# The first layer's way in, written out: statistics of the second half ahead of the split of the first, stores counted by batch

## The chip, the cores and the metric

One core of one Trainium2 chip runs the whole program. The metric is device time in microseconds (us) of one execution. The core has five engines that run their own instruction lists side by side and meet at semaphores: TensorE (PE: matrix products, with PEld for its weight loads), VectorE (DVE), ScalarE (ACT), GpSimd (POOL) and SyncE (SP, which here only issues DMAs). An engine works its list in order, so whatever stands behind a waiting instruction waits too.

## What is computed

Input x has 4 batches of 1024 tokens of 128 values in float32. Four branches follow each other, each of the form `x = x + layernorm(branch(layernorm(x)))`:

```
x = x + LN(causal attention, 16 heads of 8 (LN(x)) @ Wo.T)      # first layer, attention
x = x + LN(shared expert + top 2 of 16 experts + residual)       # first layer, experts
x = x + LN(attention, 16 heads of 8, with biases)                # second layer, attention
x = x + LN(three blocks of quantised weights with low-rank parts) # second layer, feed-forward
```

The change touches the start of the first line alone: the first layernorm of x, the products with Wq, Wk and Wv, and the way in which queries and keys reach the attention.

## The kernel before

The 4096 tokens are 32 tiles of 128, and the way in goes through them in two rounds of 16 tiles (`ROUNDS = 2`, `RT = 16`), that is two batches to a round. Within a round the columns go in four chunks of 512 (`CH = 4`).

One round runs so:

- VectorE reads the 16 tiles for their statistics (`moments`: one instruction a tile, L923), works out the reciprocal root in a chain of some twenty tiny instructions (L928 to L951), and normalises the first 8 tiles into `xn` (L960). ScalarE normalises the other 8 (L677), once the chain is done.
- TensorE transposes the 16 tiles (L1234). ScalarE copies the transposes to `xT` (L692). For each chunk TensorE forms queries, keys and values (L1414 to L1417).
- ScalarE evacuates each chunk: queries and keys go to `qk` in float32 and as the first bf16 part to `parts` (L761, L762), values to `Vs` (L697).
- Queries and keys are needed as sums of three bf16 parts. VectorE's `split` subtracts the first part from `qk` (L1007) and casts the remainder to the second part (L1010), and GpSimd subtracts again for the third (L545), chunk by chunk.
- SyncE stores a batch's parts to DRAM scratch, two DMAs to a batch (`store_parts`, L400), when its third parts are done.

`xn`, `xT`, `qk`, `parts` and the statistics' small tiles exist once and are used by both rounds. On ScalarE, VectorE, TensorE and SyncE the two rounds are one loop over `it` (`Fori`), so on each engine all work of round 0 stands ahead of all work of round 1. Before its first evacuation of a round ScalarE waits until all stores of the round before are counted in, on one semaphore, `spA.stored`.

SyncE's list is: stores of round 0; `load_first`, which waits for those stores and then issues 48 loads for the first four head pairs (L422, L424; twelve to a pair); stores of round 1; three loads of expert weights (L492 to L494); then the attention's own DMAs, of which the first carries the transposed row maxima of pair 0 (`load_maxima`, L433).

The attention begins on TensorE with maxima of pairs 0 and 1 (score products at L1290 into PSUM, masks at L1270), which VectorE reduces (L1032). Low-rank weight products stand among them. Then the maxima of pair 0 are transposed (L1300), copied by ScalarE (L705) and sent by SyncE to where the score products read them. From the first of those products (L1322) on, the attention runs in its steady order.

Of the kernel before, what the change touches and what calls it, by code (L numbers as in the profile page):

```python
# [21 lines left out]
ALU = mybir.AluOpType  # L22
# [4 lines left out]
B, T, D = 4, 1024, 128  # L27
H, DH = 16, 8
NT = B * T // P
ROUNDS = 2  # L30
RT = NT // ROUNDS
CH, CW = 4, 512
RB = B // ROUNDS
# [45 lines left out]
def stack_kernel(nc, A, out):  # L79
    ctx = ExitStack()  # L80
    with ctx:
        def sb(name, shape, dt=fp32):
            return ctx.enter_context(nc.sbuf_tensor(name, shape, dt))
# [3 lines left out]
        def signal(name, per_round=1, credit=0):  # L87
            s = Signal(ctx.enter_context(nc.semaphore(name)), per_round, credit)
            signals.append(s)
            return s  # L90
# [37 lines left out]
        msum, mdif, m2, v1, var, rstd, nmr = (  # L128
            sb(n, [P, RT]) for n in ("msum", "mdif", "m2", "v1", "var", "rstd", "nmr"))
# [5 lines left out]
        parts = sb("parts", [P, 3, 2, CH * CW], bf16)  # L135
# [76 lines left out]
        HALF = RT // 2  # L212
# [18 lines left out]
        nA, tA = Norm("nA"), Turn("tA")  # L231
# [8 lines left out]
                s.stored = signal(f"{name}_stored", 2 * stores * 16, 16)  # L240

        spA = Split("spA", RB)

        TURN = 2
        LOADS = 4 * len(QPARTS)
# [56 lines left out]
        at1 = Attention("at1", True, scr[0], ctxT[0], rden[0])  # L302
        at2 = Attention("at2", False, scr[1], ctxT[1], rden[1])
# [14 lines left out]
        pj1 = Project("pj1", False, (flat[0], flat[1]), spare[:, 0:CH * CW], None)  # L318
# [30 lines left out]
        spB = Split("spB", RB * H)  # L349
        pj2 = Project("pj2", True, (spare[:, 0:CH * CW], spare[:, CH * CW:2 * CH * CW]), flat[2], b_out)  # L350
# [23 lines left out]
        xr = lambda it, j, n=1: x[:, bass.ds(it * RT + j, n), :]  # L374
        xn_tile = lambda j: xn[:, j, :]
# [8 lines left out]
        def _(sp):  # L384
# [10 lines left out]
            def store_parts(sp, it, bb):  # L395

                sp.wait_ge(spA.third.handle, spA.third.at(it, 2 * (bb + 1)))
                for side in range(2):
                    dst = scr[0][side][bass.ds((it * RB + bb) * H, H)].rearrange("h d j t -> (h d) j t")
                    sp.dma_start(dst, parts[:, :, side, bb * T:(bb + 1) * T]).then_inc(spA.stored.handle, 16)  # L400

            def store_shuffled(sp, it):

# [10 lines left out]
            def load_pair(sp, at, it, u):  # L414
                p = it * RING + u
                sp.wait_ge(at.t_ready.handle, at.t_ready.at(p, (1 - RING) * at.n_blocks))
                row = 0
                for k_part, n in enumerate(QPARTS):
                    for a in range(2):
                        r = HP * a + row  # L420
                        q = at.scr[0][bass.ds(p * 2 + a, 1), :, 0:n].rearrange("h d j t -> (h d) j t")
                        sp.dma_start(Qop[u][r:r + DH * n, :], q).then_inc(at.loaded[u].handle, 16)  # L422
                        k = at.scr[1][bass.ds(p * 2 + a, 1), :, k_part].rearrange("h d t -> (h d) t")
                        sp.dma_start(Kop[u][r:r + DH * n, :], k.unsqueeze(1).to_broadcast([DH, n, T]))\  # L424
                            .then_inc(at.loaded[u].handle, 16)
                    row += DH * n
# [6 lines left out]
                    sp.dma_start(Qop[u][HP * a + HR:HP * a + HR + 3, :].rearrange("j (t i) -> j t i", i=P), src)\  # L433
                        .then_inc(at.mrow_ready.handle, 16)

            def load_first(sp, at, parts_stored):

                sp.wait_ge(parts_stored.handle, parts_stored.at(1, 0))
                sp.wait_ge(ring_zeroed.handle, 2 * RING + 2)
                for u in range(RING):  # L440
                    load_pair(sp, at, 0, u)
# [23 lines left out]
                    for side in range(2):  # L465
                        project_load(sp, pj, at, it, u, side)

            def attention_dma(sp, at, parts_stored, pj):
                sp.wait_ge(parts_stored.handle, parts_stored.at(ROUNDS, 0))
                load_maxima(sp, at, 0, 0, 0)  # L470
                first = PAIRS // 2 + RING + 1
                for p in range(PAIRS):
                    it, u = divmod(p, RING)
                    if p + 1 < PAIRS:
                        load_maxima(sp, at, p + 1, (u + 1) % RING, (u + 1) % 2)
                    if p + RING < PAIRS:
                        load_pair(sp, at, it + 1, u)
                    if p == first:
                        denominators_stored(sp, at, 0)
                    if first <= p < first + 2 * CH:  # L480
                        project_load(sp, pj, at, 0, *divmod(p - first, 2))
                sp.wait_ge(at.pv_done.handle, at.pv_done.at(PAIRS - 1, TB))
                sp.wait_ge(pj.ctx.handle, pj.ctx.at(1, 0))
                project_load_all(sp, pj, at, 1)

            with sp.Fori(0, ROUNDS - 1) as it:
                for bb in range(RB):
                    store_parts(sp, it, bb)
            load_first(sp, at1, spA.stored)
            for bb in range(RB):  # L490
                store_parts(sp, ROUNDS - 1, bb)
            sp.dma_start(wg[:], A["L0_ffn_experts_wg"].rearrange("e d i -> d e i")).then_inc(experts_in.handle, 16)  # L492
            sp.dma_start(wu[:], A["L0_ffn_experts_wu"].rearrange("e d i -> d e i")).then_inc(experts_in.handle, 16)
            sp.dma_start(wd[:], A["L0_ffn_experts_wd"].rearrange("(q e) i d -> (e i) q d", e=2)).then_inc(experts_in.handle, 16)  # L494
            attention_dma(sp, at1, spA.stored, pj1)

            for it in range(ROUNDS - 1):
                store_shuffled(sp, it)
            load_first(sp, at2, spB.stored)
            store_shuffled(sp, ROUNDS - 1)  # L500
            attention_dma(sp, at2, spB.stored, pj2)
            ov = out.rearrange("b (t p) d -> p (b t) d", p=P)

            def store_out(sp, it):
# [151 lines left out]
        def _(act):  # L656
# [15 lines left out]
            def norm(act, nm, it, src, dst):  # L672

                act.wait_ge(nm.chain.handle, nm.chain.at(it + 1, 0))
                act.activation(bears_act[:], eps_col[:], ACT.Copy)  # L675
                for j in range(HALF, RT):
                    act.activation(dst(j), src(j), ACT.Identity, scale=rstd[:, j:j + 1], bias=nmr[:, j:j + 1])\  # L677
                        .then_inc(nm.done[1].handle, 1)
# [10 lines left out]
            def turn_copy(act, tn, it):  # L689
                for u in range(CH):  # L690
                    act.wait_ge(tn.turned.handle, tn.turned.at(it, u + 1))
                    act.activation(xT[:, cols(u)], bank[2 + u], ACT.Copy).then_inc(tn.ready.handle, 1)  # L692

            def values_copy(act, it, u, src, sem):

                dst = Vs[:, bass.ds(it * (RB * H // 2) + u // 2 * (H // 2), H // 2), :, u % 2 * 4:u % 2 * 4 + 4, :]
                act.activation(dst.rearrange("k q a t d -> k (q a) t d"),  # L697
                               src.rearrange("k (t h d) -> k h t d", t=4, d=DH), ACT.Copy)\
                    .then_inc(sem.handle, 1)
# [50 lines left out]


            act.wait_ge(const_made.handle, 1)
            with act.Fori(0, ROUNDS) as it:
                norm(act, nA, it, lambda j: xr(it, j), xn_tile)
                turn_copy(act, tA, it)
                act.wait_ge(spA.stored.handle, spA.stored.at(it, 0))
                for u in range(CH):
                    act.wait_ge(a_proj.handle, a_proj.at(it, u + 1))
                    o = 0 if u % 2 == 0 else 3
                    for side, s in ((0, SCALE), (1, 1.0)):  # L760
                        act.activation(qk[:, side, cols(u)], bank[o + side], ACT.Copy, scale=s)  # L761
                        last = act.activation(parts[:, 0, side, cols(u)], bank[o + side], ACT.Copy, scale=s)  # L762
                    last.then_inc(a_first.handle, 1)
                    values_copy(act, it, u, bank[o + 2], a_evac)

            act.wait_ge(ffn_t_done.handle, 1)
            act.activation(flbT[:, 0:4, :], bank[0][0:R, :], ACT.Copy).then_inc(ffn_t_copied.handle, 1)
# [115 lines left out]
        def _(dve):  # L883
# [71 lines left out]
            def norm(dve, nm, it, src, dst, ready=None, alone=False):  # L955

                for _ in moments(dve, nm, it, src, ready):
                    pass
                for j in range(RT if alone else HALF):
                    dve.tensor_scalar(dst(j), src(j), rstd[:, j:j + 1], nmr[:, j:j + 1], ALU.mult, ALU.add)\  # L960
                        .then_inc(nm.done[j // HALF].handle, 1)
# [109 lines left out]


            dve.wait_ge(const_made.handle, 1)
            with dve.Fori(0, ROUNDS) as it:
                def come(u):
                    if u == 0:
                        dve.wait_ge(x_in.handle, x_in.at(it, 16))
                        dve.memset(v1[:], 0.0)

                norm(dve, nA, it, lambda j: xr(it, j), xn_tile, come)  # L1080
                split(dve, spA, it, a_first)
            def enter_first(dve, pj, nm):

# [95 lines left out]
            for it, work in enumerate((enter_second, leave_first)):  # L1179
                beside = Beside(work(dve))  # L1180
                n = 0
                for u in range(CH):
                    for q in range(EP + 1):
                        s = n % 2
# [468 lines left out]
```

## Time and profile before

| | us |
|---|---|
| median of 3 runs (1694.73 to 1694.83) | 1694.78 |
| the profiled execution | 1692.04 |
| its span, first to last instruction | 1690.2 |
| TensorE busy in the span | 1459.6 (86%) |
| VectorE busy | 1351.2 (80%) |
| ScalarE busy | 1152.6 (68%) |
| GpSimd busy | 319.6 (19%) |
| mean granted clock of TensorE, as a share of 2.4 GHz | 0.927 |

Times within a profile count from the first instruction. A row of the timeline has the start, the duration, the engine (`PE`, `DVE`, `ACT`, `POOL`; `SPq` is SyncE issuing a DMA), the line of the kernel, the operation with what it writes and reads, and how many instructions are merged in it (`x8`); where the engine stood idle before, the idle time and who ended it follow in brackets. Instructions of one engine can overlap a little.

### The profile page before, as it was taken

How to read it: one execution, taken by the hardware profiler on the slowest of the kernel's cores; microseconds unless marked ns; L12 is line 12 of the kernel's file. 1: busy time of each engine (PE TensorE's matmuls, PEld its weight loads, DVE VectorE, ACT ScalarE, POOL GpSimd, SP SyncE). 2: the span in 40 equal slices, each digit the busy share in tenths (PEclk: the TensorE clock that was granted, in tenths of full speed). 3: DMA queues.
4: the chain of work that ended last, by engine and by line, in shares of the span. 5: the costliest groups of instructions: out<-in, count | busy, mean ns of one | idle time of the engine just before them, and what ended most of it. 6: DMA issues, size and time to landing. Idle time of an engine off the chain costs nothing. (4 is left out here: it accounts for less than half of the span.)

```text
span 1690.2 us, 37195 instructions
## 1 busy us (share of the span) xinstructions
PE 1459.6 (86%) x14376; PEld 600.2 (36%) x14376; DVE 1351.2 (80%) x2077; ACT 1152.6 (68%) x2334; POOL 319.6 (19%) x676
## 2 busy tenths in 40 slices
PE   3469999999999799999566999999999999997465
PEld 2235555555555444344221222222222222233332
DVE  3757888888888555674767999999999999966866
ACT  3417888888887434344232999999999999985243
POOL 4411222222222200010220112112211211220100
PEclk9759999999999699999865999999999999999777
DMA  4341111111121200000433101101111111101000
GB/s 99 107 118 31 39 40 39 38 37 38 55 58 29 56 1 1 1 1 14 68 62 45 25 25 34 27 25 30 31 25 27 40 45 37 29 8 52 25 0 25
DMA packets 103316, 62.91 MB, mean 37 GB/s; under 512 B 73408, under 2 KB 79632, under 8 KB 103152
## 3 DMA queue, kind: packets, MB, share of 16 engines
q1 hardware_dynamic: 91760, 52.73, 12.2%
q0 software_dynamic: 9808, 6.66, 2.0%
q8 instruction: 113, 1.85, 0.4%
q10 hardware_dynamic: 1584, 1.26, 0.3%
q14 instruction: 51, 0.42, 0.1%
HBM read 39.84 MB, written 19.92 MB: 35 GB/s over the span
## 5 line engine op out<-in xcount | busy, mean ns | idle before, releaser
L1032 DVE TENSOR_REDUCE negm<-wide 128x1 f32<-128x1024 f32 (+3 forms) x896 | 942.1, 1105 | 108.5 <-PE wide L1270 81.4
L717 ACT ACTIVATE Pr<-bank 128x512 f32<-128x512 f32 (+3 forms) x1792 | 893.7, 552 | 120.6 <-PE bank L1270 56.1
L1344 PE MATMUL bank<-Pr,Vop 128*32 128x256 f32 (+1 forms) x6912 | 549.6, 378 | 26.9 <-ACT cst L725 26.3
L1290 PE MATMUL wide<-Kop,Qop 48*128 48x512 bf16 (+3 forms) x1792 | 527.1, 374 | 45.4 <-DVE negm L1032 38.2
L1322 PE MATMUL bank<-Qop,Kop 51*128 51x512 bf16 (+3 forms) x1984 | 537.1, 344 | 13.2 <-issue 6.9
L1322 PEld LDWEIGHTS bank<-Qop,Kop 51*128 51x128 bf16 x1984 | 138.8, 93 | 337.0 <-ACT Pr L717 259.8
L1344 PEld LDWEIGHTS bank<-Pr,Vop 128*32 128x32 f32 x6912 | 142.6, 108 | 262.8 <-ACT Pr L717 122.4
L591 POOL DMA_DIRECT2D ctxT<-cst x256 | 139.6, 559 | 158.6 <-ACT cst L725 157.4
L1290 PEld LDWEIGHTS wide<-Kop,Qop 48*128 48x128 bf16 x1792 | 118.7, 94 | 90.5 <-DVE negm L1032 64.6
L561 POOL TENSOR_TENSOR mp<-negm,nought 128x16 bf16<-128x16 f32 x64 | 13.8, 215 | 722.9 <-DVE negm L1032 722.9
L1270 PE MATMUL bank<-corner,corner_eye 64*128 64x64 bf16 x1024 | 110.1, 191 | 0.0
L1270 PE MATMUL wide<-corner,corner_eye 64*128 64x64 bf16 x1024 | 109.9, 193 | 0.0
L1270 PEld LDWEIGHTS bank<-corner,corner_eye 64*128 64x128 bf16 x1024 | 92.0, 97 | 15.6 <-issue 2.1
L1270 PEld LDWEIGHTS wide<-corner,corner_eye 64*128 64x128 bf16 x1024 | 91.1, 98 | 13.9 <-issue 3.6
L837 ACT ACTIVATE Pr<-bank 128x512 f32<-128x512 f32 (+1 forms) x36 | 21.5, 597 | 71.1 <-PE wide L1526 62.2
L1538 PE MATMUL bank<-Pr,wd 128*128 128x512 f32 x128 | 66.7, 603 | 2.9 <-DVE Pr L1192 2.9
L1234 PE MATMUL wide<-ident,xn 128*128 128x128 f32 x96 | 19.3, 377 | 57.8 <-DVE xn L960 57.8
L837 ACT ACTIVATE Pr<-wide 128x512 f32<-128x512 f32 (+1 forms) x36 | 21.5, 597 | 69.6 <-PE wide L1526 63.6
L545 POOL TENSOR_TENSOR parts<-qk,parts 128x1024 bf16<-128x1024 f32 x16 | 37.7, 2355 | 145.3 <-DVE parts L1010 145.3
L705 ACT ACTIVATE mst<-bank 48x128 bf16<-48x128 f32 x64 | 17.0, 266 | 55.4 <-PE bank L1300 54.2
L675 ACT ACTIVATE bears_act<-eps_col 128x1 f32<-128x1 f32 x8 | 1.6, 203 | 78.0 <-DVE nmr L951 78.0
L1190 DVE TENSOR_TENSOR Pr<-Pr,bank 128x512 f32<-128x512 f32 x32 | 22.0, 688 | 39.7 <-ACT Pr L837 39.6
(260 smaller groups left out, 1407.8 us busy)
## 6 DMA issues: line engine op xcount, KB each, us to landing
ctxT<-cst POOLq DMA_DIRECT2D x256, 18.0 KB, 2.1
scr_0q<-parts SPq DMA_DIRECT2D x4, 768.0 KB, 3.9
scr_0k<-parts SPq DMA_DIRECT2D x4, 768.0 KB, 5.3
Qop<-scr_0q SPq DMA_DIRECT2D x64, 48.0 KB
Kop<-scr_0k SPq DMA_DIRECT2D x64, 48.0 KB
parts<-ctxT SPq DMA_DIRECT2D x12, 256.0 KB, 3.4
parts<-rden SPq DMA_DIRECT2D x12, 256.0 KB, 3.6
scr_1q<-parts SPq DMA_DIRECT2D x64, 48.0 KB, 2.2
```

What stands on the lines that cost most here:

```text
L545: pool.tensor_tensor(parts[:, 2, :, c], qk[:, :, c], parts[:, 1, :, c], ALU.subtract).then_inc(sp_.third.handle, 1)
L591: pool.dma_start(dst, cst[p % 2][32 * k:32 * k + DH + 1, :].rearrange("r (j i) -> r j i", i=P))\
L717: act.activation(by_head(Pr[kt % 4])[:, a, c:c + n], at.bank[e][:, 0:n], ACT.Exp)\
L837: act.activation(sil[n % 2][0:rows, :], bank[3 * (n % 2)][0:rows, :], ACT.Silu).then_inc(e_sil.handle, 1)
L1032: dve.tensor_reduce(negm[u % 2][:, heads[0]:heads[-1] + 1, qt], src, AX.X, ALU.max, negate=True)\
L1190: dve.tensor_tensor(h1[s], sil[s], up, ALU.mult).then_inc(e_h1.handle, 1)
L1234: return pe.transpose(dst, src, ident[:])
L1270: last = pe.matmul(out[:, g * HP:(g + 1) * HP], corner_eye[rows, kind, g, :], corner[rows, kind, :], start=False, stop=g == 1)
L1290: last = pe.matmul(w[:, 0:m], Qop[u][rows, tok(qt)], Kop[u][rows, c:c + m], start=True, stop=not diag)
L1322: last = pe.matmul(at.bank[e][:, c:c + n[par]], Kop[u][rows, tok(kt)], q, start=True, stop=not diag)
L1344: last = pe.matmul(pv[32 * k:32 * k + 32, lo * P:hi * P], Vop[u][:, kt, a, :], by_head(Pr[kt % 4])[:, a, c:c + (hi - lo) * P], start=kt == ...
L1538: pe.matmul(bank[6], wd[:, q - 1, :] if q else swd[:], h2[n % 2][0:rows, :], start=q == 0, stop=q == EP).then_inc(e_down.handle, 1)
```

## The change

The loops over the two rounds on SyncE's stores, ScalarE and VectorE are written out. On VectorE the statistics and the eight normalised tiles of both rounds now stand ahead of both splits; between the reads of round 1's tiles and its chain a wait for TensorE's transposes of round 0 is put in, since `rstd` and `xn` are used again. ScalarE's order stays norm, copy of transposes, evacuation, round by round; but its wait for the stores of round 0 is taken apart: each batch has a semaphore of its own (`a_half`), and in round 1 chunk 0 waits for batch 0 and chunk 2 for batch 1. SyncE waits for both where it waited for the one. TensorE's loop, GpSimd's list and the second layer are as they were. The core of the diff:

```diff
+        a_half = [signal(f"a_half{bb}", 2 * 16) for bb in range(RB)]
...
-                    sp.dma_start(dst, parts[:, :, side, bb * T:(bb + 1) * T]).then_inc(spA.stored.handle, 16)
+                    sp.dma_start(dst, parts[:, :, side, bb * T:(bb + 1) * T]).then_inc(a_half[bb].handle, 16)
...
+            def parts_stored(sp, at, rounds):
+
+                if at is at1:
+                    for s in a_half:
+                        sp.wait_ge(s.handle, s.at(rounds, 0))
+                else:
+                    sp.wait_ge(spB.stored.handle, spB.stored.at(rounds, 0))
...
-            with act.Fori(0, ROUNDS) as it:
-                norm(act, nA, it, lambda j: xr(it, j), xn_tile)
-                turn_copy(act, tA, it)
-                act.wait_ge(spA.stored.handle, spA.stored.at(it, 0))
+            def evacuate(act, it):
+
                 for u in range(CH):
                     act.wait_ge(a_proj.handle, a_proj.at(it, u + 1))
+                    if it and u % 2 == 0:
+                        act.wait_ge(a_half[u // 2].handle, a_half[u // 2].at(it, 0))
...
+            norm(act, nA, 0, lambda j: xr(0, j), xn_tile)
+            turn_copy(act, tA, 0)
+            evacuate(act, 0)
+            norm(act, nA, 1, lambda j: xr(1, j), xn_tile)
+            turn_copy(act, tA, 1)
+            evacuate(act, 1)
...
-            with dve.Fori(0, ROUNDS) as it:
+            for it in range(ROUNDS):
                 def come(u):
                     if u == 0:
                         dve.wait_ge(x_in.handle, x_in.at(it, 16))
                         dve.memset(v1[:], 0.0)
 
-                norm(dve, nA, it, lambda j: xr(it, j), xn_tile, come)
+                for i, _ in enumerate(moments(dve, nA, it, lambda j: xr(it, j), come)):
+                    if it and i == CH - 1:
+                        dve.wait_ge(tA.turned.handle, tA.turned.at(0, CH))
+                for j in range(HALF):
+                    dve.tensor_scalar(xn_tile(j), xr(it, j), rstd[:, j:j + 1], nmr[:, j:j + 1], ALU.mult, ALU.add)\
+                        .then_inc(nA.done[0].handle, 1)
+            for it in range(ROUNDS):
                 split(dve, spA, it, a_first)
```

## Rows read from the trace of the kernel before

**Rows 1.** Busy time by stage: us, busy us of each engine (instructions), PEclk, DMA share, GB/s.

```profile
121.80:600.00 478.20, 447.11 (x6641) 242.65 (x6642) 377.93 (x553) 365.14 (x847) 113.81 (x294) 0.96 0.15 41
```

**Rows 2.** Timeline of VectorE: statistics, tiles and splits of both rounds, first maxima.

```profile
39.39 1.23 DVE L1007 TENSOR_TENSOR qk<-qk,parts 128x1024 f32<-128x1024 f32 x1 [8.43 <-ACT parts L762]
...
41.94 2.77 DVE L1007 TENSOR_TENSOR qk<-qk,parts 128x1024 f32<-128x1024 f32 x1 [0.59 <-ACT parts L762]
...
52.71 0.07 DVE L1078 MEMSET v<- 128x16 f32 x1
52.90 2.98 DVE L923 BATCH_NORM_STATS2 st<-x 128x6 f32 x15
...
59.41 2.14 DVE L960 TENSOR_SCALAR xn<-x,rstd,nmr 128x128 f32 x8
...
70.04 1.22 DVE L1007 TENSOR_TENSOR qk<-qk,parts 128x1024 f32<-128x1024 f32 x1 [8.49 <-ACT parts L762]
...
83.26 2.34 DVE L1032 TENSOR_REDUCE negm<-wide 128x1 f32<-128x1024 f32 x2
```

**Rows 3.** Timeline of ScalarE: end of round 0, tiles and evacuation of round 1.

```profile
47.35 0.63 ACT L697 ACTIVATE Vs<-wide 128x512 f32 x1
59.41 0.20 ACT L675 ACTIVATE bears_act<-eps_col 128x1 f32<-128x1 f32 x1 [11.43 <-DVE nmr L951]
59.53 3.19 ACT L677 ACTIVATE xn<-x,nmr,rstd 128x128 f32 x8
...
67.95 0.60 ACT L761 ACTIVATE qk<-bank 128x512 f32<-128x512 f32 x1 [2.89 <-PE wide L1417]
...
73.47 0.60 ACT L761 ACTIVATE qk<-bank 128x512 f32<-128x512 f32 x1 [0.42 <-PE wide L1417]
```

**Rows 4.** Timeline of TensorE: transposes, a last chunk's products, first maxima.

```profile
29.99 3.85 PE L1234 MATMUL wide<-ident,xn 128*128 128x128 f32 x16 [6.18 <-DVE xn L960]
...
42.61 1.02 PE L1414 MATMUL wide<-xT,WT 128*128 128x512 f32 x2
...
44.33 1.05 PE L1417 MATMUL wide<-WT,xT 128*128 128x128 f32 x8
...
60.58 3.85 PE L1234 MATMUL wide<-ident,xn 128*128 128x128 f32 x16 [15.19 <-DVE xn L960]
...
78.69 0.61 PE L1290 MATMUL wide<-Kop,Qop 48*128 48x512 bf16 x4 [2.65 <-ACT Vs L697]
```

**Rows 5.** Timeline of SyncE's issues: first store, first load, pair 0's last, maxima.

```profile
48.58 0.60 SPq L400 DMA_DIRECT2D scr_0q<-parts  x1
...
60.80 0.40 SPq L422 DMA_DIRECT2D Qop<-scr_0q  x1
...
67.34 0.29 SPq L424 DMA_DIRECT2D Kop<-scr_0k  x1
...
118.57 1.69 SPq L433 DMA_DIRECT2D Qop<-mst  x2
```

**Rows 6.** Busy time in short windows (columns as in rows 1).

```profile
22.00:23.00 1.00, 1.00 (x6) 1.00 (x7) 0.97 (x6) 0.01 (x1) 0.00 (x0) 1.00 0.00 0
...
48.00:49.00 1.00, 0.00 (x0) 0.00 (x0) 1.00 (x1) 0.00 (x0) 0.55 (x1) 0.93 0.00 0
...
54.00:55.00 1.00, 0.00 (x0) 0.00 (x0) 1.00 (x6) 0.00 (x0) 0.96 (x1) 0.50 0.01 2
...
65.00:66.00 1.00, 1.00 (x3) 0.41 (x2) 0.00 (x0) 0.06 (x1) 0.00 (x0) 0.54 0.15 49
...
68.80:69.20 0.40, 0.40 (x2) 0.19 (x1) 0.00 (x0) 0.40 (x2) 0.00 (x0) 1.00 0.05 15
...
104.00:105.00 1.00, 1.00 (x4) 0.77 (x4) 0.00 (x0) 0.00 (x0) 0.00 (x0) 0.50 0.73 172
```

**Rows 7.** Busy time at the start of attention, two windows (columns as in rows 1).

```profile
126.00:132.00 6.00, 6.00 (x59) 2.56 (x57) 3.47 (x4) 3.04 (x7) 0.00 (x0) 0.60 0.00 0
...
138.00:150.00 12.00, 11.34 (x176) 5.94 (x170) 9.92 (x11) 10.05 (x24) 3.41 (x9) 1.00 0.17 41
```

More of the change, by code:

```diff
@@ L434, in load_maxima, with load_first @@
                         .then_inc(at.mrow_ready.handle, 16)
-            def load_first(sp, at, parts_stored):
-                sp.wait_ge(parts_stored.handle, parts_stored.at(1, 0))
+            def parts_stored(sp, at, rounds):
[4 more added lines that the diff above has]
+                    sp.wait_ge(spB.stored.handle, spB.stored.at(rounds, 0))
+            def load_first(sp, at):
+                parts_stored(sp, at, 1)
                 sp.wait_ge(ring_zeroed.handle, 2 * RING + 2)
@@ L466, in project_load_all, with attention_dma @@
                         project_load(sp, pj, at, it, u, side)
-            def attention_dma(sp, at, parts_stored, pj):
-                sp.wait_ge(parts_stored.handle, parts_stored.at(ROUNDS, 0))
+            def attention_dma(sp, at, pj):
+                parts_stored(sp, at, ROUNDS)
                 load_maxima(sp, at, 0, 0, 0)
@@ L484, in attention_dma @@
                 project_load_all(sp, pj, at, 1)
[L486 to L489, printed above, removed]
+            for bb in range(RB):
+                store_parts(sp, 0, bb)
+            load_first(sp, at1)
             for bb in range(RB):
@@ L494, in _ @@
             sp.dma_start(wd[:], A["L0_ffn_experts_wd"].rearrange("(q e) i d -> (e i) q d", e=2)).then_inc(experts_in.handle, 16)
-            attention_dma(sp, at1, spA.stored, pj1)
+            attention_dma(sp, at1, pj1)
             for it in range(ROUNDS - 1):
                 store_shuffled(sp, it)
-            load_first(sp, at2, spB.stored)
+            load_first(sp, at2)
             store_shuffled(sp, ROUNDS - 1)
-            attention_dma(sp, at2, spB.stored, pj2)
+            attention_dma(sp, at2, pj2)
             ov = out.rearrange("b (t p) d -> p (b t) d", p=P)
```

## The prediction

> **What bounds the kernel now.** I read the windows by stage first. From 121.8 us on TensorE works nearly all of the time, 447 of 478 us up to 600 [rows 1], and nothing in the diff touches that stage: the change can only move the point at which it begins. So the next view is the timeline of the first 122 us, engine by engine, looking at each row for the idle time ahead of it and who ended it. VectorE (DVE) stands idle for 8.43 us from 30.96 until ScalarE (ACT) hands it the first chunk at 39.39 [rows 2]. Then it splits round 0, ending about 52.7, and only then begins round 1's statistics (52.71) and normalising (59.41, 8 tiles in 2.14, so to 61.55) [rows 2]. ACT ended its last evacuation of round 0 at 47.35 + 0.63 = 47.98 and waits 11.43 us for those statistics [rows 3]; TensorE waits 15.19 us for the normalised tiles [rows 4]. Round 1 is therefore started by VectorE's order of work, with two engines waiting and an earlier hole of the same length unused. The split of round 1 runs from 70.04 until the first maximum of attention at 83.26 [rows 2]. TensorE had filled the first maxima banks from 78.69 [rows 4], 4.6 us before, so this maximum waited for VectorE. That is the path: statistics of round 1, ACT's tiles, transposes, projections, evacuation, split, maxima, first scores.
>
> **The moved statistics (VectorE).** The moved piece takes 61.55 - 52.71 = 8.84 us. It now starts at 39.39 - 8.43 = 30.96. Its input, the second half of x, is there: the DMA engines are silent by 22 to 23 [rows 6]. After its 16 reads it waits for TensorE's transposes of round 0, which end at 29.99 + 3.85 = 33.84 [rows 4]; the reads, the first 3.2 us of the piece (52.90 + 2.98 - 52.71), end about 34.1, so that added wait should be empty. Queued behind it on VectorE is the whole split of round 0, and behind that the stores and every load. The piece ends at 30.96 + 8.84 = 39.80 and a little issue time, say 39.85, where the split used to start at 39.39. So 8.4 us are hidden in the hole and 0.45 us are exposed.
>
> **What that exposure pushes.** The split of round 0, POOL's third parts, the first stores (48.58) and the loads, whose first issue at 60.80 waits for the stores to land, each go 0.45 us later [rows 5]: loads from 61.25. A bound from below is 0. From above: a subtraction of the split took 1.23 us alone and 2.77 beside POOL [rows 2]. In a new order one more of them might collide, 1.54 us more. I take 0.45, as both kinds of row keep their count, and keep 0 to 2.0.
>
> **Round 1, now ready early.** Statistics and VectorE's eight tiles are done at 39.85, so ACT goes straight from 47.98 into its own eight tiles: 59.53 + 3.19 - 59.41 = 3.31 us, to 51.3 [rows 3]. TensorE's wait for the banks of round 0 is over at the same 47.98. It transposes the first chunks meanwhile, and the last four tiles after 51.3, at 3.85 / 16 = 0.24 each [rows 4]: 52.3.
>
> **TensorE's clock here.** From 52.3 to the first evacuation there are two prices. In round 1 of this trace it was 67.95 - (60.58 + 3.85) = 3.52 us [rows 3, 4], at a granted clock that was at its low level (1.2 GHz) until it rose late in 65 to 66 [rows 6]. At the high level one chunk of projections took 44.33 + 1.05 - 42.61 = 2.77 [rows 4], 2.9 with the handover. The clock fell within 48 to 49 after TensorE had stopped at 45.38 [rows 4, 6]; now TensorE takes up work at 48.05, before that point, and no row shows which level it keeps. Evacuation starts at 55.2 (high) or 55.8 (low), against 67.95: 12.2 to 12.7 us earlier. The Trainium skill (TensorE: Matmul & The Clock Gate, Part 1) says the slow level is the state of rest and that sustained work releases it. By that rule, taken to mean that the rest before 48.05 still counts, the sum is the low one, 55.8; the rows on the fall and the rise agree with its order of events, and no run here shows a short rest.
>
> **The added waits (ACT).** The stores are now counted by batch, and ACT's third chunk, not its first, waits for the second batch. Batch 0's data is out by 54 to 55 (that window has 0.01 of a share left) [rows 6]. With 0.45 and the time to see it, that is 55.0 at most, so the first chunk at 55.2 to 55.8 does not wait. Batch 1 has landed when the loads start: 61.25. The third chunk followed the first by 73.47 - 67.95 = 5.52 [rows 3], so it would start at 60.7 to 61.3: a wait of 0 to 0.55 us. Behind it on ACT is only the rest of the evacuation, and VectorE runs on the second chunk meanwhile. I charge 0.2. With the old single count the first chunk itself would have stood until 61.25, so counting by batch is worth about 5.5 us of the gain. The two new waits on SP in front of the loads end with the same store as before: nothing.
>
> **Split and first maximum.** The split's first step came 70.04 - 67.95 = 2.09 after the evacuation began, and 13.22 us lay from there to the first maximum [rows 2, 3]. So that maximum comes at 55.2 + 2.09 + 13.22 + 0.2 = 70.7, or 71.1 with the low clock and no wait. What is late next are the loads: the twelfth DMA of the first pair is issued at 67.34 and in 68.8 to 69.2 the DMA engines carry 0.05 of their share [rows 5, 6]. Landing thus lies about 69.2, now 69.65. TensorE's first four score products take about 0.6 [rows 4]: 70.3. It would be ready 0.4 us ahead of VectorE, no longer 4.6. I take 70.9: 83.26 - 70.9 = 12.4 us.
>
> **From there to 121.8.** Maxima, low-rank products and the transposed maxima follow one another, so they move as a block. One thing in that stretch does not move with them, but goes 0.45 the other way. SP's list behind the loads (stores of round 1, expert weights) must be over when the transposed maxima are to be sent, at 118.57 before and at 106.2 now [rows 5]. The DMA engines carry that list's data through most of 104 to 105 [rows 6], now to about 105.2: 1.0 us to spare. That is a cap, a gain of about 13.4. Removing the loops of ACT, VectorE and SP costs or gives nothing I can see: VectorE went over its loop's end without a gap (52.71) [rows 2].
>
> **Sum.** The profiled execution took 1692.04 us (span 1690.2); less 12.4 this is 1679.6. The median of the runs is 1694.78, 2.7 above that execution. The saved piece lies ahead of all that differs, so I take it off the median: **1682.4 us**. Own range: gain 13.4 (the cap) to 10.8 (one collision more, 1.54 us on the stores), 1681.4 to 1684.0.
>
> **Rivals.** *The stores of round 0 take over as the bound.* If the shifted split meets POOL in all three of its other subtractions, stores, loads and ACT's third chunk come 3 x 1.54 = 4.6 us later and the first maximum goes to about 75.9: gain 7.4, 1687.4 us. For it: the third chunk has almost no slack to the stores. Against: each chunk's handover order is the same as now. *The start is early but nothing comes of it,* the change not doing what it says for the time: the transposed maxima would have to go out no earlier than now, for instance because the small DMAs stand behind weights until 118. Time 1692 to 1695. Against: the DMA engines are through with the weights by 105.2. *Slower, by TensorE's clock at the start of attention.* Place: the first pairs from the first scores on, at the low level now in part of 126 to 132 and full in 138 to 150. ACT, which paces with it, is busy 3.04 of 6 there and 10.05 of 12 after [rows 7], 0.51 against 0.84, so a microsecond at the low level loses 0.39. To give back 12.4 and be 3.4 slower, the clock would have to stay low (12.4 + 3.4) / 0.39 = 40 us longer. Against: the work of that stretch is unchanged. The Trainium skill (same page, A second HAM failure mode) tells of a kernel whose short pauses between groups of products kept the clock changing; rows of 138 to 150 here show it steady.
>
> **How the numbers follow.** Forecast 1682.4: 0.74. Stores bind, 1684.0 to 1687.4: 0.12. Still more than the cap, under 1681.4 (the weights' end does not hold the small DMAs up): 0.03. Nothing comes of it: 0.07. Slower: 0.04. About 0.2%, 3.4 us, is what a measurement of this kernel can tell from no change. So faster 0.89, same 0.07, slower 0.04. The range takes in the forecast and the nearer part of the first rival: 1681.0 to 1686.0.
>
> **What the new profile would show.** Right: VectorE's second statistics start near 31 and end in tiles near 39.9; the first subtraction at 39.9; ACT's second set of tiles directly behind 47.98; its evacuation from 55 to 56; loads from 61.2; the first maximum near 70.9, the first scores near 109.4; an unchanged stage behind. Wrong: VectorE idle at the wait for the transposes; a long wait of ACT's first or third chunk for stores; TensorE waiting for the first loads at the first maxima; or the transposed maxima's DMAs going out with a delay behind the weights.

## The result, and the profile after

Five executions of the changed kernel took 1685.80 to 1689.06 us, median 1686.55; those of the kernel before beside them had a median of 1694.83. The ratio is 0.995 with an interval of 0.9936 to 0.9965: 8.3 us faster, where 12.4 was forecast, and 0.55 us above the range. The profiled execution of the changed kernel took 1686.55 with a span of 1684.7; the one of before 1692.04 and 1690.2. Three more comparisons of the same two kernels came later (below); they gave 0.9906, 0.9928 and 0.9945.

In the timeline of the changed kernel VectorE does what the forecast said. Lines are now those of the changed file: for VectorE L1093 was L1078, L1099 normalises as L960 did, L1022 was L1007, L1047 was L1032; for ScalarE L705, L685 and L769 were L697, L677 and L761; for TensorE L1255, L1435, L1436, L1438 and L1311 were L1234, L1414, L1415, L1417 and L1290; SyncE's lines are one further.

```profile
30.57 0.07 DVE L1093 MEMSET v<- 128x16 f32 x1
...
37.34 2.14 DVE L1099 TENSOR_SCALAR xn<-x,rstd,nmr 128x128 f32<-128x128 f32 x8
39.40 1.22 DVE L1022 TENSOR_TENSOR qk<-qk,parts 128x1024 f32<-128x1024 f32 x1
...
58.78 1.23 DVE L1022 TENSOR_TENSOR qk<-qk,parts 128x1024 f32<-128x1024 f32 x1 [6.01 <-ACT parts L770]
...
72.00 2.34 DVE L1047 TENSOR_REDUCE negm<-wide 128x1 f32<-128x1024 f32 x2
```

The second statistics start at 30.57, their tiles end at 39.48, and the first subtraction starts at 39.40, where it stood at 39.39 [rows 2]: the hole took the moved piece whole. The first maximum came at 72.00 instead of 83.26.

ScalarE, and then TensorE, in the same execution:

```profile
47.24 0.63 ACT L705 ACTIVATE Vs<-wide 128x512 f32<-128x512 f32 x1
47.72 0.23 ACT L683 ACTIVATE bears_act<-eps_col 128x1 f32<-128x1 f32 x1
47.81 3.19 ACT L685 ACTIVATE xn<-x,nmr,rstd 128x128 f32<-128x128 f32 x8
...
56.69 0.60 ACT L769 ACTIVATE qk<-bank 128x512 f32<-128x512 f32 x1 [3.75 <-PE wide L1438]
```

```profile
48.00 1.09 PE L1255 MATMUL wide<-ident,xn 128*128 128x128 f32 x8 [2.72 <-ACT Vs L705]
...
51.06 1.11 PE L1255 MATMUL wide<-ident,xn 128*128 128x128 f32 x4 [0.42 <-ACT xn L685]
51.96 1.91 PE L1435 MATMUL bank<-xT,WT 128*128 128x512 f32 x2
53.67 1.92 PE L1436 MATMUL bank<-xT,WT 128*128 128x512 f32 x2
...
69.01 0.62 PE L1311 MATMUL wide<-Kop,Qop 48*128 48x512 bf16 x4 [4.17 <-issue]
```

The wait of 11.43 us for statistics [rows 3] is gone. In its place ScalarE waits 3.75 us for the first projections, whose queries and keys took 1.91 and 1.92 us; before, the last chunk's queries took 1.02 [rows 4]. (`<-issue` at 69.01 says that the trace shows nobody who ended that wait; the first products of the maxima start there, 1.66 us after the last load of pair 0 is issued.) The windows by stage show why (us, busy us of PE, PEld, DVE, ACT and POOL, then the granted clock as a share of 2.4 GHz, DMA share, GB/s):

```profile
48.00:49.00 1.00, 1.00 (x8) 0.85 (x8) 1.00 (x1) 1.00 (x4) 0.55 (x1) 1.00 0.00 0
49.00:50.00 1.00, 0.57 (x3) 0.48 (x3) 1.00 (x2) 1.00 (x4) 0.82 (x1) 0.50 0.17 63
54.00:55.00 1.00, 1.00 (x2) 0.34 (x2) 0.00 (x0) 0.00 (x0) 0.97 (x1) 0.50 0.01 2
55.00:56.00 1.00, 1.00 (x5) 0.62 (x4) 0.00 (x0) 0.00 (x0) 0.00 (x0) 0.59 0.00 0
...
660.00:670.00 10.00, 10.00 (x24) 4.68 (x24) 1.71 (x3) 0.60 (x1) 0.00 (x0) 0.66 0.00 0
```

The clock fell to its low level at 49, although TensorE had taken up work again at 48.00, and rose only within 55 to 56. The last window lies in the experts' stage, some 590 us after the first maximum: a low stretch that the trace of before does not have there.

SyncE's issues in the same execution:

```profile
48.57 0.60 SPq L401 DMA_DIRECT2D scr_0q<-parts  x1
...
60.83 0.40 SPq L423 DMA_DIRECT2D Qop<-scr_0q  x1
...
67.35 0.29 SPq L425 DMA_DIRECT2D Kop<-scr_0k  x1
...
107.32 14.08 SPq L434 DMA_DIRECT2D Qop<-mst  x4
```

Stores and loads kept their places to 0.03 us [rows 5], and the transposed maxima went out at 107.32, 11.25 us earlier. So the way in brought 11.3 us in this pair of traces, 1.1 less than forecast. What else is missing in the total lies behind it. From the first exponential to the last context of the first attention both take the same time (447.4 and 447.0 us). From ScalarE's first to last silu the experts' stage takes 245.05 us instead of 241.39, with the low stretch at 660; the last stage, from ScalarE's first copy in it to the end, takes 173.9 instead of 172.6; and the two spans end only 5.5 us apart.

### The profile page after: what moved, and what is told of

It reads as the page before. It is cut to its first block and busy times, and to the rows that moved or that the text cites. A ratio compares the mean times of both kernels' runs of the same rounds, so it can differ in the third digit from the quotient of the medians.

```text
span 1684.7 us, 37068 instructions
## 1 busy us (share of the span) xinstructions
PE 1463.4 (87%) x14376; PEld 600.4 (36%) x14376; DVE 1350.2 (80%) x2077; ACT 1151.3 (68%) x2334; POOL 321.0 (19%) x676
## 3 DMA queue, kind: packets, MB, share of 16 engines
q1 hardware_dynamic: 91760, 52.73, 12.3%
## 5 line engine op out<-in xcount | busy, mean ns | idle before, releaser
L1047 DVE TENSOR_REDUCE negm<-wide 128x1 f32<-128x1024 f32 (+3 forms) x896 | 941.8, 1102 | 108.0 <-PE wide L1291 80.5
L1311 PE MATMUL wide<-Kop,Qop 48*128 48x512 bf16 (+3 forms) x1792 | 526.6, 373 | 45.3 <-DVE negm L1047 36.6
L1311 PEld LDWEIGHTS wide<-Kop,Qop 48*128 48x128 bf16 x1792 | 118.7, 94 | 90.3 <-DVE negm L1047 63.0
L1255 PE MATMUL wide<-ident,xn 128*128 128x128 f32 x96 | 18.8, 365 | 47.4 <-DVE xn L975 38.0
L1211 DVE TENSOR_TENSOR Pr<-Pr,wide 128x512 f32<-128x512 f32 x32 | 22.0, 687 | 39.3 <-ACT Pr L852 38.7
```

Source lines behind the costliest of these rows:

```text
L1047: dve.tensor_reduce(negm[u % 2][:, heads[0]:heads[-1] + 1, qt], src, AX.X, ALU.max, negate=True)\
L1211: dve.tensor_tensor(h1[s], sil[s], up, ALU.mult).then_inc(e_h1.handle, 1)
L1311: last = pe.matmul(w[:, 0:m], Qop[u][rows, tok(qt)], Kop[u][rows, c:c + m], start=True, stop=not diag)
```

## Experiments

**Two traces of each kernel, unedited.** The first question was whether the loss behind the way in belongs to the change.

> The kernel before, unchanged, for a second trace of it. Two theories on where 4 us of the forecast gain of 12.4 went. LATER CLOCK: the way in hands attention over some 12 us earlier, and a part is lost behind it because TensorE's granted clock is low in other stretches than before. By it the two traces of this same kernel agree until the first layer's attention is over, and where their total differs, stretches at the low clock differ too: 1690 to 1696 us, most likely 1694.8 with low stretches that the first trace (1692.0) lacks. WAY IN: the loss is in the way in alone. By it nothing behind the attention matters and both traces should keep one shift throughout.

> The changed kernel, unchanged, for a second trace of it. LATER CLOCK: first maximum again at 72.0, the last context of the first attention again 12.1 us earlier than before, and differences in the rest only where the granted clock differs; total 1684.5 to 1689. WAY IN: same total, 1686.5, within 0.3 us at every stage.

Twelve executions of the kernel before took 1690.57 to 1700.17 us. In its second trace the way in itself differs, against both theories: ScalarE's evacuation and VectorE's first maximum come 1.6 us earlier than in [rows 2, 3], as the timelines of the two engines show:

```profile
66.36 0.60 ACT L761 ACTIVATE qk<-bank 128x512 f32<-128x512 f32 x1 [2.36 <-PE wide L1417]
...
81.68 2.34 DVE L1032 TENSOR_REDUCE negm<-wide 128x1 f32<-128x1024 f32 x2
```

Yet its span is 1695.8, 5.6 us longer than the first. It has a low stretch within 671 to 675 that the first lacks, which costs little (the experts' stage takes 242.0 us against 241.4); most lies in the last stage, 177.0 us against 172.6. The changed kernel's executions of that session took 1678.26 to 1684.67, three of the four below the 1684.5 to 1689 expected, ratio 0.9906 (0.989 to 0.9922). Its second trace had the first maximum at 71.49 and again the low stretch in the experts' stage. So executions of one kernel differ by more than what had to be explained; neither kernel keeps one shift against the other from stage to stage.

**TensorE kept at work in the pause of the way in.**

```diff
                     last.then_inc(a_proj.handle, 1)
+                for _ in range(24):
+                    turn(WT[:, W_Q, :], bank[7][:, 0:P])
```

> The changed kernel with 24 transposes of a weight into an unused PSUM bank behind each round's projections (extra work whose result nobody reads), so that TensorE works through the 2.7 us in which it waited for ScalarE between the rounds. Theory: the wait let the clock fall at 49, and the slow projections cost 1.2 us of the forecast. Then the clock stays high until the projections of round 1 end, evacuation starts at 55.0 to 55.3 instead of 56.7, and the first maximum comes at 70.4 to 70.9 instead of 72.0. Rival: the clock falls all the same, as the rest of the work is too broken up, and the first maximum stays at 72.0. What the total does is open: 1.1 us less by the way in alone, anything within 5 us of it if the clock behind the attention depends on where the program stands.

TensorE's and VectorE's timelines in this kernel:

```profile
45.32 2.78 PE L1255 MATMUL bank<-ident,WT 128*128 128x128 f32 x24
48.20 1.09 PE L1255 MATMUL wide<-ident,xn 128*128 128x128 f32 x8
...
51.75 1.11 PE L1435 MATMUL bank<-xT,WT 128*128 128x512 f32 x2
52.70 1.02 PE L1436 MATMUL bank<-xT,WT 128*128 128x512 f32 x2
...
70.33 2.34 DVE L1047 TENSOR_REDUCE negm<-wide 128x1 f32<-128x1024 f32 x2
```

The products took 1.11 and 1.02 instead of 1.91 and 1.92, evacuation began at 54.65, and the first maximum came at 70.33. The granted clock was 1.00 in every window from 44 to 57 (and again in the last kernel below, which has the same extra work), so the fall of the clock goes back to the pause, and the slow projections behind it cost the 1.7 us between this and the first trace. In the third and fourth traces below, which have no extra work, the clock fell as well, but earlier, and it was high again before the projections began; they lose nothing by it. In the total the extra work brought nothing: the five executions took 1680.05 to 1682.90, mean 1681.2, beside 1680.5 for the changed kernel without it.

**The old single count, all else as changed.**

```diff
-                    if it and u % 2 == 0:
-                        act.wait_ge(a_half[u // 2].handle, a_half[u // 2].at(it, 0))
+                    if it and u == 0:
+                        for s in a_half:
+                            act.wait_ge(s.handle, s.at(it, 0))
```

> The changed kernel with one part undone: ScalarE's first chunk of round 1 waits for the stores of both batches, as the old single count made it, instead of batch 0 for chunk 0 and batch 1 for chunk 2. If counting by batch carries part of the gain, the first chunk starts at 60.9 instead of 56.7, the first maximum at 76.2 instead of 72.0 and the total is 4.2 us longer as far as the clock behind leaves it so (1690.7, 1688 to 1694). Rival: the counting is cover only, and the first maximum stays within 0.5 us of 72.0.

ScalarE's and VectorE's timelines in this kernel:

```profile
60.49 0.60 ACT L770 ACTIVATE qk<-bank 128x512 f32<-128x512 f32 x1 [8.62 <-DMA scr_0k<-parts]
...
76.50 2.35 DVE L1048 TENSOR_REDUCE negm<-wide 128x1 f32<-128x1024 f32 x2
```

ScalarE stood 8.62 us until the second batch's stores had landed, and the first maximum came 4.5 to 6.6 us later than in the traces of the changed kernel. The mean of four executions was 1686.4, 5.9 above the unedited changed kernel beside it (1680.5) and 3.3 above its mean over all sessions (1683.1); each of the two sets of four spreads over 6 us, so the first maximum is the firmer figure. Counting by batch carries about half of the gain, once the statistics stand early.

**Counting by batch alone, on the kernel before.**

```diff
...
-            with act.Fori(0, ROUNDS) as it:
+            for it in range(ROUNDS):
                 norm(act, nA, it, lambda j: xr(it, j), xn_tile)
                 turn_copy(act, tA, it)
-                act.wait_ge(spA.stored.handle, spA.stored.at(it, 0))
                 for u in range(CH):
                     act.wait_ge(a_proj.handle, a_proj.at(it, u + 1))
+                    if it and u % 2 == 0:
+                        act.wait_ge(a_half[u // 2].handle, a_half[u // 2].at(it, 0))
```

SyncE's stores and waits are changed as in the change itself.

> The kernel before with one part of the change alone: stores counted by batch and waited for by chunk, VectorE's order as before. The forecast says that this alone is worth nothing, as ScalarE reaches its first chunk of round 1 at 66 to 68, when all stores of round 0 have landed (60.8): first maximum at 81.7 to 83.3 as in the traces of before, mean total within 2 us of 1694.7. Rival: the single wait cost something in front of round 1; then the first maximum is earlier than 81.

VectorE's first maximum in the timeline of this kernel, where its line is L1040:

```profile
82.11 2.34 DVE L1040 TENSOR_REDUCE negm<-wide 128x1 f32<-128x1024 f32 x2
```

It lies between the 83.26 and 81.68 of the two traces of before. Ratio 0.9997 (0.9988 to 1.0007): nothing, as forecast. By itself the wait has long been met; it costs only where round 1 is early. Writing out the loops of ScalarE and SyncE, which this kernel does too, gives nothing either.

**TensorE kept at work in the last stage, on both kernels.** The edit is the same in both:

```diff
+            def busy(n):
+                for _ in range(n):
+                    turn(ident[:], bank[7][:, 0:P])
...
                 if it:
+                    busy(80)
                     project_out(pj2, it, W_OUT)
+                    busy(140)
...
                     last.then_inc(f_var.handle, 1)
+                    busy(16)
```

> The kernel before with TensorE kept at work through the pauses of the last stage: 16 transposes of the identity into an unused PSUM bank while it waits for each reciprocal, 80 and 140 in the two long pauses between the rounds (extra work, nobody reads it). Theory LATER CLOCK: executions of one kernel differ by up to 9 us mostly because stretches at the low granted clock fall differently in the last stage. Then this kernel has few low stretches after 1515 us, is shorter than before by 5 to 12 us (1683 to 1690), and its executions agree within 3 us. Rival: the spread comes from elsewhere; the time gets no shorter (1693 to 1699) and the spread stays.

> The changed kernel with the same extra work in the last stage. With the lottery of the last stage taken out on both sides, what the way in gave should show in the total: LATER CLOCK says 9.5 to 12 us below before_busy_tail, at 1672 to 1679. Rival (the first measurement, 8.3, is what the change gives, the rest being lost behind the way in for good): 6 to 9 us below it.

The last stage of the kernel before, of that kernel with the extra work, and of the changed one with it (columns as above):

```profile
1517.00:1690.20 173.20, 102.39 (x336) 56.63 (x336) 117.04 (x271) 71.21 (x111) 13.51 (x12) 0.81 0.09 26
```

```profile
1516.00:1686.60 170.60, 133.21 (x652) 86.17 (x652) 116.87 (x271) 70.92 (x111) 13.58 (x12) 0.91 0.09 26
```

```profile
1508.00:1678.70 170.70, 133.46 (x653) 86.29 (x652) 116.86 (x271) 70.87 (x111) 13.57 (x12) 0.91 0.09 26
```

With a mean clock of 0.91 instead of 0.81 the stage takes the same time in both kernels (170.0 and 170.1 us from ScalarE's first copy of the stage to the end; 172.6 and 177.0 in the two traces of before). The executions took 1688.08 to 1690.68 (mean 1689.5) and 1674.40 to 1680.56 (mean 1677.2): 12.3 us apart. For the kernel before the mean is 5.3 us under the unedited one beside it (1694.8), and the spread shrank to 2.6 us. For the changed one the spread was still 6.2, so the last stage is not the only place. The two traces show another: their first exponentials are 12.6 us apart and their ends 7.9, because the experts' stage takes 245.0 us in the changed kernel's trace, the longest of its four executions, and 241.4 in the other.

**A delay on the path at the end of the way in.**

```diff
...
+            for n in range(10):
+                dve.memset(pause[:], 0.0).then_inc(paused.handle, 1)
+                dve.wait_ge(paused.handle, paused.at(0, n + 1))
             attention_max(dve, at1, behind_first)
```

> The changed kernel with ten memsets of 512 columns, one after the other (some 5.7 us), on VectorE between the split of round 1 and the first maximum. Does a shift of the way in's end go through one to one? If so: first maximum near 77.5, first scores 5.7 later, the last context of the first attention 5.7 later, and the total longer by 5.7 as far as low stretches fall alike (4 us either way). Rival: the stage behind has slack against the way in; then the last context comes less than 4 us later.

VectorE's timeline in this kernel, with the first of the ten memsets and the first maximum:

```profile
69.95 0.48 DVE L1115 MEMSET pause<- 128x512 f32 x1
...
76.39 2.36 DVE L1049 TENSOR_REDUCE negm<-wide 128x1 f32<-128x1024 f32 x2
```

The first maximum came 6.5 us later than in the third trace below (69.87). Over eleven executions the mean is 1689.0 (1683.33 to 1694.97), 5.9 above the mean of all executions of the changed kernel: on average the shift goes through. Against the third trace it seems not to: the first exponential is 6.5 us later, but the last context of the first attention only 1.6 and the span, 1681.8, only 0.5. A low stretch at the end of that attention stood elsewhere, as the windows by stage of this kernel show:

```profile
540.00:560.00 20.00, 18.32 (x228) 8.61 (x225) 15.50 (x67) 15.33 (x35) 5.93 (x9) 1.00 0.03 7
```

The third trace has 0.66 for the clock in that window, the fourth 0.98 (below). Against the fourth, then, the shift goes through whole: 6.5 us at the first maximum, 6.6 at the first exponential and at the last context, 6.7 at the end. One trace against another that differs in its low stretches would have called a delay of 6.5 us free.

**The changed kernel twice more.**

> The changed kernel once more, for a third trace and more executions beside the kernel before. LATER CLOCK: first maximum at 71.4 to 72.1 again; total anywhere from 1678 to 1689 as in the runs so far, with a mean near 1683.5. Rival (one of the earlier two sessions is the rule): within 1.5 us of 1686.5, or within 1.5 us of 1679.5.

> The changed kernel again, for its mean and one more trace. If the first measurement's 8.3 was the draw of one session, the mean of these executions lies between 1679 and 1687 and the mean over all sessions stays 10 to 12 us under that of before. If the experts' stage meets a low stretch at about 658 us because of where the program now stands, this trace has it too, and the stage lasts 245.0 instead of 241.4.

The timelines of TensorE, then of ScalarE and VectorE, in the third trace:

```profile
46.93 2.82 PE L1255 MATMUL wide<-ident,xn 128*128 128x128 f32 x12 [2.72 <-ACT Vs L705]
...
50.56 1.04 PE L1435 MATMUL bank<-xT,WT 128*128 128x512 f32 x2
```

```profile
54.15 0.60 ACT L769 ACTIVATE qk<-bank 128x512 f32<-128x512 f32 x1 [2.28 <-DMA scr_0k<-parts]
...
60.48 0.60 ACT L769 ACTIVATE qk<-bank 128x512 f32<-128x512 f32 x1 [1.33 <-DMA scr_0k<-parts]
...
69.87 2.36 DVE L1047 TENSOR_REDUCE negm<-wide 128x1 f32<-128x1024 f32 x2
```

Here the first maximum is earlier than the 71.4 to 72.1 expected. The projections ran at the high level, and both added waits bind: ScalarE stands 2.28 us for batch 0 and 1.33 for batch 1. The clock had fallen in this trace too, from within 46 to 47 until within 50 to 51, under the transposes instead of the projections; in the fourth from within 47 to 48 until within 50 to 51. Windows of the third trace, then of the fourth:

```profile
47.00:48.00 1.00, 1.00 (x5) 1.00 (x6) 1.00 (x1) 1.00 (x4) 1.00 (x1) 0.50 0.00 0
...
49.00:51.00 2.00, 1.76 (x9) 1.12 (x8) 1.97 (x2) 2.00 (x6) 2.00 (x1) 0.70 0.78 291
...
540.00:560.00 20.00, 18.36 (x162) 7.87 (x159) 10.34 (x53) 12.27 (x28) 7.42 (x11) 0.66 0.05 10
...
640.00:670.00 30.00, 30.00 (x101) 15.84 (x100) 11.01 (x18) 14.17 (x31) 0.00 (x0) 0.89 0.00 1
```

```profile
49.00:51.00 2.00, 1.67 (x10) 1.27 (x9) 1.97 (x2) 2.00 (x6) 2.00 (x1) 0.56 0.77 285
...
540.00:560.00 20.00, 17.24 (x187) 10.23 (x186) 11.09 (x55) 13.37 (x28) 8.05 (x12) 0.98 0.06 13
...
640.00:670.00 30.00, 29.94 (x101) 14.58 (x101) 12.21 (x32) 12.63 (x23) 0.00 (x0) 0.94 0.00 1
```

Up to the first exponential these two executions of one program agree to 0.13 us. In the fourth the clock stays high through 540 to 560, and it is 5.0 us ahead at the last context and 6.2 at the end. The traces side by side (us from the first instruction):

| trace | first maximum | first exponential | last context of first attention | span |
|---|---|---|---|---|
| before | 83.26 | 122.53 | 569.51 | 1690.2 |
| before, second | 81.68 | 120.92 | 568.66 | 1695.8 |
| changed | 72.00 | 111.47 | 558.91 | 1684.7 |
| changed, second | 71.49 | 110.74 | 558.19 | 1682.8 |
| changed, third | 69.87 | 109.34 | 556.79 | 1681.3 |
| changed, fourth | 69.92 | 109.21 | 551.79 | 1675.1 |
| changed, with the ten memsets | 76.39 | 115.79 | 558.41 | 1681.8 |

The sessions' comparisons were 0.9928 (0.9915 to 0.9941) and 0.9945 (0.993 to 0.996). All 20 executions of the changed kernel in four sessions: mean 1683.1, 1676.91 to 1689.06. The 68 of the kernel before beside them: mean 1694.3, 1690.57 to 1700.17. The difference of the means is 11.2 us. Time goes with the mean granted clock: of the 20 executions the six at 0.931 or more took 1676.91 to 1681.67 us, the six at 0.928 or less 1683.66 to 1689.06. That alone does not say which of the two moves the other; the extra work in the last stage does, there.

**Both pieces of extra work on the changed kernel.** The edit joins the two above.

> The changed kernel with both pieces of extra work, in the pause of the way in and in those of the last stage: a version that may beat both kernels. By the runs so far: first maximum 69.8 to 70.5, last stage 170 us long, mean total 1674 to 1678, every execution under 1681. Rival: the extra work moves the low stretches elsewhere and the mean stays at that of the changed kernel, 1683.6.

Six executions: 1667.70 to 1679.94, mean 1673.9, ratio 0.989 (0.987 to 0.9911), beside 1682.0 for the changed kernel and 1693.1 for the kernel before in the same session. It beats both. The last stage took 166.8 us, less than the 170 expected. The way in is then held by the stores: evacuation at 54.11 after a wait of 2.46 us for batch 0.

## Why the forecast missed, point by point

*The moved statistics* fitted the hole, as forecast. The exposed 0.45 us was too much: the split began where it had, and nothing was pushed; the term is zero within 0.03. *The stores and loads* therefore stayed, and the wide bound of 0 to 2.0 was not needed. *ScalarE's list* went from round 0 straight into round 1 at 47.72, as forecast.

*TensorE's clock in the way in* was a term sized too narrowly. The forecast gave 55.2 to 55.8 for the first evacuation; the four traces have 56.69, 56.18, 54.15 and 54.17. In the first two, queries and keys both ran at the low level, which the price from round 1 of the trace of before did not hold, as there the clock rose after the queries; in the other two, neither did. The reading of the Trainium skill (TensorE: Matmul & The Clock Gate, Part 1) that gave the later end pointed the right way in the first two traces only. The same Part of the Trainium skill also says that the number of slow products at a start differs from run to run of one kernel. The traces agree, here in the middle of a kernel: all four products of the first queries and keys were slow in the first trace and none in the third, with the first evacuation 2.5 us apart.

*The added waits* were put at 0 to 0.55 us. They were empty where the projections ran slowly and 2.28 and 1.33 where they ran fast; early projections then wait for stores, so the stores are the floor. They hold the loads too: in the third trace TensorE's products for the first maxima, which follow the loads, end at 69.79, just when VectorE is done with the split. Counting by batch was put at about 5.5 us, and undoing it cost 4.5 to 6.6 at the first maximum.

*The first maximum*, forecast at 70.9, came at 72.00 in the first trace and at 70.8 in the mean of the four. That the mean agrees is luck: no trace lies there, two are at 71.5 to 72.0 and two at 69.9. *From there to the first scores* the stretch moved as a block: 11.26 us at the maximum, 11.06 at the first exponential. The cap by the expert weights was not reached, though in the third trace the transposed maxima went out at 105.20, with the DMA engines silent from 105 on.

*The step that failed* is in the sum: "The saved piece lies ahead of all that differs, so I take it off the median", and an own range made of terms of the way in alone. The stage behind does differ, in the kernel before as in the changed one, and with it where TensorE's clock goes low: 447.4 or 442.6 us for the same 32 pairs, 245.05 or 241.4 for the same experts, 172.6 or 177.0 for the same last stage. Single executions of the changed kernel lie up to 12 us apart (11.3 within the session of the fourth trace) and the means of its sessions up to 6; as the sessions did not all run on one chip, a part of the latter may be the chip. Of the 4.1 us by which the first comparison fell short, 1.1 is the way in of the traced pair, with its slow projections. The rest lies behind it, 3.0 us in the medians and 5.6 in the traced pair. The warning stood in the forecast's own numbers: the profiled execution was 2.7 us under the median of its own kernel, and this was read as an offset instead of as a spread. So the mechanism of the way in held and, over all sessions, its size was close (11.2 us of 12.4), but 1686.55 lay outside a range that left the spread out. That 11.2 is so near to what the way in brings by itself is partly a balance: behind the first exponential the four traces of the changed kernel lose 2.6 us in the mean against the two of before in the experts' stage, and win 1.1 in the first attention and 1.8 in the last stage. The 0.2% named as what a measurement can tell was too small as well: four comparisons of the same two kernels reach from 0.9906 to 0.995.

*The rivals.* Stores as the bound occurred, but as a floor at a first maximum of 69.8, not as a loss, and not through the collisions with GpSimd that the rival named: the stores kept their places. (Its 4.6 us on the forecast's 70.9 make 75.5, not 75.9.) That nothing comes of it is excluded by every session. The slower rival named the right resource, TensorE's clock, in the wrong role: the low stretch at the start of attention did not get longer (it ended within 117 to 118, 6 us after the first exponential; before within 130 to 131, 8 us after), and what differed came and went in later stages, a few microseconds at a time.

What stays open: why an execution meets a low stretch at a given place or not. The longer experts' stage appeared in three of the four traces of the unedited changed kernel, but the fourth is without most of it (242.1). It was there once more in the changed kernel with extra work in the last stage, which is the same up to that point, and in none of the four traces with the kernel before's order on VectorE (241.4 to 242.0), nor in the four of the changed kernel with an edit ahead of that stage (241.4 to 242.2). The new timing may favour it, by 3.7 us where it happens; no run shows that or why.

## What to carry to other kernels

Look for idle time of an engine ahead of the wait that you want to shorten: work that is already on its list behind may fit into that hole whole, and then check which single wait elsewhere was only harmless because the work came late. Before a range is written, ask how far executions of the unchanged kernel lie apart and why; a gap between the profiled execution and the median is such a spread, and it belongs in the range of a forecast as small as this one, three quarters of a percent. Compare means over several sessions, or stage by stage in several traces, before a few microseconds are put down to a cause.

## What the runs showed of the hardware

The same program, 0.13 us apart at its first exponential, ended 6.2 us apart with the same work. In the trace that ended earlier the granted clock was 0.98 instead of 0.66 in one stretch of 20 us. Low-level stretches of the way in began at 46.7 to 49 us, whether TensorE had already taken up work again or not. In the changed kernel they ended at 50 to 51 in two traces and at 55 to 56 in the other two, and the first projections ran at the high level or the low accordingly; which it was differed from execution to execution. Transposes that nobody reads, put into TensorE's pause of the way in, kept the granted clock at 1.00 there, without a gain in the total by themselves (1681.2 us against 1680.5 beside it). In the pauses of the last stage they raised the mean clock from 0.81 to 0.91 and took 5.3 us off the mean of the kernel before. Both together took 8.1 us off the changed one beside them.
